# A bucket-sorted adjacency build in a four-layer graph network: sums kept in PSUM at addresses from registers

## The chip, the cores and the metric

One core of a Trainium2 chip runs the whole program in one launch. The metric is the device time of that core in microseconds (us); lower is better.

## What is computed, cut to what matters

The reference is four graph layers over 1250 nodes with 512 features and 40000 edges. Layer 0 needs, three times, the mean of the neighbours, and layer 1 their plain sum; layer 3 weights each edge:

```python
deg = maximum(segment_sum(ones, dst), 1)
h_neigh = segment_sum(h[src], dst) / deg      # L0, three times
agg = segment_sum(h[send], rec)               # L1
agg = segment_sum(feature[src] * edge_w, dst) # L3
```

The kernel turns these into matmuls with two 1250x1250 matrices: the count matrix (how many edges go from s to d) and the weight matrix (the sum of their weights). This change is about how the two matrices are made from the edge list.

## The kernel before, in words

Nodes are cut into 10 tiles of 125, so a matrix has 100 blocks (buckets) of 125x125; edges are laid out as 125 partitions by 320 columns. The kernel is written stage by stage: inside a stage the engines meet at semaphores, and `gate` between stages makes all of them wait for each other (POOL only where `pool=True`). Nothing reorders the instructions: each engine does them as they are written.

- **Ranking** (lines 1152 to 1228) gives every edge a slot: a lane (0 to 127) in one of 412 chunks of 128 slots, a chunk holding edges of one bucket alone. At its end SP stores `counts` and waits for that and for the store of `x` (`x_stored`).
- After it POOL blanks `sums`, the 12.5 MB of both matrices in SBUF (line 1238), which needs the room of `x` and of the working buffers; then `scatter_edges` on POOL writes 320 sets of edge records to DRAM (line 770), for later layers.
- **Sort** (lines 1245 to 1281): for each of the 320 columns DVE makes a one-hot over the chunks (`chunk_hot`, line 1255), one over the lanes (`lane_hot`, 1253) and two lane one-hots times source and destination (`lane_field`, 1257); ACT makes two more from `lane_hot` times the weight's high and low half (1267); PE adds four matmuls of 412 columns (1279). Four buffers are in rotation. The sums are the sorted edges, `slots`.
- **Build** (lines 1292 to 1334): for each chunk DVE makes one-hots of source and destination (1301, 1302), ACT two times the weight (1321, 1322), PE multiplies them in two matmuls of 250 and 125 columns (1332, 1334) into the bank `n % 8`, and DVE reads the chunk's bucket number from SBUF into a register (`value_load`, 1310) and adds the bank to that bucket of `sums` at an address from the register (1315).
- **Split** (lines 1342 to 1372): row by row the weights of `sums` are split into f16 halves on ACT and DVE and stored (`weight_table`, SP, 1369), and the counts copied to `adj`.
- **Reload** (lines 1375 to 1428): `x` comes back from DRAM, the first weights are loaded by SP (`ring.issue`, line 117), the in-degrees are summed by 30 matmuls (1402) and inverted (1393, 1395), and `transposes` makes `xT` and the f16 halves `xs` of `xn` again (428 to 451). Then layer 0 begins with `aggregate` (1413).
- After layer 0's graph part the stage `edges_in` reads the records back (1473), and `gather_counts` on POOL starts 352 single-row gathers (949) that `messages` of layer 2 waits for. The weight matrices are first read in layer 3.

## Time and profile before

| | |
|---|---|
| median of 3 runs | 4838.83 us (4837.63 to 4840.38) |
| the profiled execution, its own time | 4839.84 us |
| its span on the core | 4838.0 us |
| PE busy | 3557.1 us (74%), mean clock 0.835 |
| DVE busy | 2390.8 us (49%) |
| ACT busy | 1518.1 us (31%) |
| POOL busy | 1382.4 us (29%) |

The span is the time from the first to the last instruction of the profiled execution; what lies around it is 1.8 us. Busy time leaves out what an engine's queue does itself: loading a register, arithmetic on registers, branches and waits. Such work is shown under the engine's name with a q (DVEq). PEld is the loading of weights into the matmul engine.

### The profile page before, as it was taken

The numbers are of one execution on the slowest core, as the hardware profiler recorded it, in microseconds if no ns is written. First come the engines' busy times: TensorE is split into PE (matmuls) and PEld (weight loads), VectorE is DVE, ScalarE is ACT, GpSimd is POOL, SyncE is SP. The second block draws the span as 40 slices with busy tenths as digits, with TensorE's granted clock in tenths as the row PEclk, the third lists the DMA queues.
The fourth block names the chain that finished last, engine by engine and source line by source line (L and its number), as shares of the span: only waits on it lengthen the run. The fifth ranks groups of instructions, "written<-read, shape, count | busy, mean of one in ns | idle before, by whom it ended". The sixth has DMA issues, their size and how long they took to land.

```text
span 4838.0 us, 52629 instructions
## 1 busy us (share of the span) xinstructions
PE 3557.1 (74%) x16532; PEld 2025.4 (42%) x16532; DVE 2390.8 (49%) x5462; ACT 1518.1 (31%) x3213; POOL 1382.4 (29%) x1339
## 2 busy tenths in 40 slices
PE   2766996662888369787997986776872888749994
PEld 1443333331554246445554642222541446426662
DVE  5399998884333653534444013434246112346664
ACT  2202777773111100241231210001411142327773
POOL 1088777700000577730000017774001000010002
PEclk9856995555989579898898999998986888869997
DMA  1000000002000000100001446766003000026664
GB/s 67 22 6 2 4 4 4 4 1 91 18 18 18 30 18 18 36 27 26 18 17 45 142 141 196 199 199 145 18 27 106 25 22 14 1 69 215 228 224 151
DMA packets 174251, 316.36 MB, mean 65 GB/s; under 512 B 37290, under 2 KB 57758, under 8 KB 173680
## 3 DMA queue, kind: packets, MB, share of 16 engines
q1 hardware_dynamic: 100144, 179.71, 11.3%
q0 software_dynamic: 58624, 104.44, 8.8%
q10 hardware_dynamic: 15296, 29.92, 1.7%
q8 instruction: 93, 1.52, 0.1%
q14 instruction: 94, 0.77, 0.1%
HBM read 264.42 MB, written 49.17 MB: 65 GB/s over the span
## 4 chain that ended last, share of the span: by engine, by line
PE 51%; DVE 23%; POOL 7%; issue 5%; DMA 5%; ACT 4%; DVEq 2%; SPq 2%; ACTq 0%; POOLq 0%; PEldq 0%; PEld 0%
PE ps L328 25%; PE ps L337 9%; PE ps L2502 4%; PE ps L1413 4%; DVE lane_field L1257 3%; DVE sums L1315 3%; POOL gathered L1956 3%; PE ps L2008 2%; POOL pair_hot L1160 2%; DMA gathered<-rel_table,index_stage 2%; DVE lane_hot L1253 2%; DVE chunk_hot L1255 2%; DVE chunk_hots L1301 1%; PE ps L2225 1%; PE ps L324 1%
## 5 line engine op out<-in xcount | busy, mean ns | idle before, releaser
L328 PE MATMUL ps<-weights_split,xT 128*125 128x512 f16 (+1 forms) x3240 | 697.6, 376 | 14.8 <-DVEq L267 11.4
L1956 POOL DMA_INDIRECT gathered<-rel_table,index_stage x352 | 359.0, 1020 | 867.6 <-DVE index_stage L1965 769.7
L328 PEld LDWEIGHTS ps<-weights_split,xT 128*125 128x125 f16 x3240 | 436.9, 138 | 263.6 <-issue 33.8
L2008 PE MATMUL ps<-gathered,weighted_hot 128*125 128x512 f32 x704 | 343.1, 635 | 152.4 <-DMA gathered<-rel_table,index_stage 134.4
L770 POOL DMA_INDIRECT edge_table<-record_stage,slot_stage x320 | 385.0, 1203 | 121.9 <-issue 86.3
L949 POOL DMA_INDIRECT count_stage<-count_table,row_stage x352 | 358.9, 1020 | 134.3 <-issue 99.6
L1279 PE MATMUL ps<-chunk_hot,lane_field 125*128 125x412 f16 x1280 | 265.1, 342 | 56.3 <-DVE lane_field L1257 50.6
L1332 PE MATMUL ps<-chunk_hots 128*125 128x250 f16 x412 | 193.5, 470 | 146.6 <-ACT chunk_hots L1322 144.1
L2008 PEld LDWEIGHTS ps<-gathered,weighted_hot 128*125 128x125 f32 x704 | 133.1, 198 | 362.1 <-issue 292.1
L148 DVE TENSOR_TENSOR weights_split<-weights_in,weights_split 128x2048 f16<-128x2048 f32 (+1 forms) x55 | 123.2, 2250 | 293.3 <-ACT weights_split L135 293.3
L337 PE MATMUL ps<-xT,weights_split 128*128 128x417 f16 (+1 forms) x1296 | 242.6, 351 | 27.6 <-DVEq L267 12.7
L1267 ACT ACTIVATE lane_field<-lane_hot,w_high 125x128 f16<-125x128 f16 x320 | 128.5, 402 | 321.1 <-DVE lane_hot L1253 317.7
L2527 DVE TENSOR_TENSOR weights_split<-weights_in,weights_split 128x2048 f16<-128x2048 f32 x72 | 165.1, 2292 | 114.9 <-ACT weights_split L2522 114.9
L526 ACT ACTIVATE rstd<-rstd 125x10 f32<-125x10 f32 x10 | 2.1, 212 | 660.3 <-DVE rstd L555 660.3
L337 PE MATMUL ps<-group_xT,weights_split 128*128 128x256 f16 x1728 | 195.9, 275 | 16.3 <-ACT group_hT L2535 8.2
L1981 DVE TENSOR_TENSOR x<-ps,x 125x512 f32 x88 | 60.9, 692 | 294.1 <-PE ps L2008 294.1
L1315 DVE TENSOR_TENSOR sums<-ps,sums 125x250 f32 x412 | 172.4, 418 | 67.6 <-issue 46.2
L2410 POOL DMA_INDIRECT rel_table<-xn,place x20 | 23.9, 1194 | 614.9 <-SPq L267 609.1
L1321 ACT ACTIVATE chunk_hots<-chunk_hots,slots 128x125 f16<-128x125 f16 x412 | 165.2, 401 | 102.1 <-DVE chunk_hots L1302 101.0
L135 ACT ACTIVATE weights_split<-weights_in 128x2048 f16<-128x2048 f32 (+1 forms) x55 | 102.4, 1871 | 295.7 <-DVEq L1621 150.4
L518 PE MATMUL ps<-ident,xn 125*128 125x125 f32 x360 | 83.8, 406 | 150.4 <-DVE xn L571 125.6
L1279 PEld LDWEIGHTS ps<-chunk_hot,lane_field 125*128 125x128 f16 x1280 | 101.0, 98 | 220.3 <-DVE lane_field L1257 167.3
(506 smaller groups left out, 6786.6 us busy)
## 6 DMA issues: line engine op xcount, KB each, us to landing
weights_in<-in_L_ffn_we SPq DMA_DIRECT2D x72, 1024.0 KB, 5.6
rel_table<-rel_out ACTq DMA_DIRECT2D x80, 250.0 KB
weights_in<-in_L_ffn_W SPq DMA_DIRECT2D x18, 512.0 KB, 4.7
group_rows<-rel_table SPq DMA_DIRECT2D x18, 512.0 KB, 6.1
pick_table<-group_out ACTq DMA_DIRECT2D x18, 512.0 KB, 5.4
weights_in<-in_L_ffn_experts SPq DMA_DIRECT2D x8, 1024.0 KB, 5.8
weights_in<-in_L_gnn_W_rel SPq DMA_DIRECT2D x8, 1024.0 KB, 7.4
weights_in<-in_L_ffn_tv_W SPq DMA_DIRECT2D x16, 512.0 KB, 4.8
```

The source lines that it names most:

```text
L328: last = pe.matmul(dst, srcT[:, a, k, tile_of(t)], w[:, b, k, :], start=start, stop=stop and k == k_blocks - 1 and a == 1)
L337: last = pe.matmul(dst, w[:, a, k, f * 128:(f + 1) * 128], srcT[:, b, k, lo:lo + n], start=k == 0 and a + b == 0, stop=k == k_blocks - 1 a ...
L770: pool.indirect_dma_start(edge_table, bass.IndirectOffsetOnAxis(ap=slot_stage[:, b, j:j + 1], axis=0), record_stage[:, b, j, :], None).the ...
L949: pool.indirect_dma_start(count_stage[:, b, j:j + 1], None, count_table, bass.IndirectOffsetOnAxis(ap=row_stage[:, b, j:j + 1], axis=0)).t ...
L1279: last = pe.matmul(ps[:, f, 0:NCH], lane_field[:, b, f], chunk_hot[:, b], start=n == 0, stop=n == EC - 1)
L1315: dve.tensor_tensor(a, ps[0:TP, n % 8, 0:2 * TP], a, ALU.add).then_inc(added, 1)
L1321: act.activation(hot[:, n % 4, 2], hot[:, n % 4, 1], ACT.Copy, scale=slots[:, 2, n:n + 1])
L1332: pe.matmul(ps[0:TP, n % 8, 0:2 * TP], h[:, 0], h[:, 1:3].rearrange("p a n -> p (a n)"), start=True, stop=False)
L1413: last = pe.matmul(ps[:, b, 0:n], xs[:, part, t, f * 128:(f + 1) * 128], adj[:, t, lo:lo + n], start=t + part == 0, stop=t == NT - 1 and p ...
L1956: pool.indirect_dma_start(got[:, s, j, :], None, table, bass.IndirectOffsetOnAxis(ap=index[:, s, j:j + 1], axis=0)).then_inc(rows_in[s], 16)
L2008: last = pe.matmul(bank(s), hot[:, s, j, :], got[:, s, j, :], start=j == 0, stop=j == GJ - 1)
L2502: last = pe.matmul(bank(4 + t, 128), hT[:, pa, KD * h + k, t * 128:(t + 1) * 128], wd[:, pb, k, :], start=h == 0 and k + pa + pb == 0, sto ...
```

## The change

- The chunks are rounded up to a multiple of 8: 416 instead of 412. `x`, `xT` and `staging` keep their place in SBUF for the whole kernel, so nothing is stored and reloaded; `xs` is made on POOL during the sort. SP no longer waits for the stores at the end of the ranking. The blanking of `sums` is gone.
- The sort makes its one-hots for eight columns at a time, in two buffers: one `tensor_tensor` of 1024 columns for `lane_hot`, eight chunk one-hots as before, and two of 1024 for the fields.
- The build makes the one-hots of eight chunks with two DVE instructions of 2000 columns each. PE reads two registers per chunk, the place in PSUM and the number of bucket pairs that must have been emptied, waits on the latter, and multiplies into PSUM at the former without a start flag, so that chunks of one bucket add up there. A pair of buckets has a bank; ACT copies out each finished pair and writes zeros to the bank, and SP stores each finished row of weights in f32.
- `scatter_edges` starts after the build, `edges_in` and `gather_counts` after layer 0's experts. The split into halves is done by POOL in `split_weights` beside layer 2's relation products, between two new gates.
- The degrees are summed and inverted without a stage of their own, and the second `transposes` is gone.

```diff
-NCH += -NCH % 4
+NCH += -NCH % 8
...
-c_x = ExitStack()
-x = sbuf(c_x, "x", [TP, NT, D])
-def work_buffers(c):
+x = sbuf(ctx, "x", [TP, NT, D])
+xT = sbuf(ctx, "xT", [128, 2, KD, N], F16)
+staging = sbuf(ctx, "staging", [128, 4, D])
+counts = sbuf(ctx, "counts", [TP, NT, NE])
...
+weight_sums = nc.dram_tensor("weight_sums", (N, N), F32, kind="Internal").ap()
...
+def split_weights(c):
+    full = sbuf(c, "weight_full", [TP, 2, N])
+    half = sbuf(c, "weight_half", [TP, 2, 2, N], F16)
...
+    @block.gpsimd
+    def _(pool):
+        def fetch(i):
+            pool.dma_start(full[:, i % 2], weight_sums[tile_of(i), :]).then_inc(full_in[i % 2], 16)
+        fetch(0)
+        for i in range(NT):
+            b = i % 2
+            pool.wait_ge(full_in[b], 16 * (i // 2 + 1))
+            if i >= 2:
+                pool.wait_ge(half_out[b], 16 * (i // 2))
+            pool.tensor_copy(half[:, b, 0], full[:, b]).then_inc(split_chain, 1)
+            pool.wait_ge(split_chain, 2 * i + 1)
+            if i + 1 < NT:
+                fetch(i + 1)
+            pool.tensor_tensor(half[:, b, 1], full[:, b], half[:, b, 0], ALU.subtract).then_inc(split_chain, 1)
+            pool.wait_ge(split_chain, 2 * i + 2)
+            pool.dma_start(weight_table[:, tile_of(i), :].rearrange("a p n -> p a n"), half[:, b]).then_inc(half_out[b], 16)
+        for b in range(2):
+            pool.wait_ge(half_out[b], 16 * (NT // 2))
...
-            dve.tensor_scalar(bucket_of[:], ps[0:1, 5, 0:NCH], float(NB - 1), None, ALU.min)
+            link(dve.tensor_scalar(bucket[:, 0], ps[0:1, 5, 0:NCH], float(NB - 1), None, ALU.min))
+            dve.tensor_scalar(bucket[:, 1], bucket[:, 0], 1, None, ALU.bitwise_and)
+            link(dve.tensor_scalar(bucket[:, 0], bucket[:, 0], 1, None, ALU.arith_shift_right))
+            dve.tensor_scalar(place_of[:, 1], bucket[:, 0], 1.0, None, ALU.add)
+            link(dve.tensor_scalar(bucket[:, 2], bucket[:, 0], 7, None, ALU.bitwise_and))
+            link(dve.tensor_scalar(bucket[:, 2], bucket[:, 2], 512.0, None, ALU.mult))
+            dve.scalar_tensor_tensor(out=place_of[:, 0], in0=bucket[:, 1], scalar=float(2 * TP), in1=bucket[:, 2],
+                                     op0=ALU.mult, op1=ALU.add)
+            dve.tensor_scalar(pair_end[:], last_chunk[0:1, :].rearrange("p (n o) -> p n o", o=2)[:, :, 1],
+                              1.0, None, ALU.add)
         @block.tensor
...
             def _(sp):
                 sp.wait_ge(counts_ready, 1)
                 sp.dma_start(count_table.rearrange("(t p r) o -> p t (r o)", p=TP, r=NE), counts[:]).then_inc(counts_stored, 16)
-                sp.wait_ge(counts_stored, 16)
-                sp.wait_ge(x_stored, 16)
 gate(pool=True)
-c_x.close()
-c_sums = ExitStack()
...
+c_xs = ExitStack()
+xs = sbuf(c_xs, "xs", [TP, 2, NT, D], F16, side="right")
 with ExitStack() as c:
...
         @block.vector
         def _(dve):
-            for n in range(EC):
-                b, col = n % 4, (n % Q) * STEPS + n // Q
...
+            for i in range(STEPS):
+                b = i % 2
+                if i >= 2:
+                    dve.wait_ge(sorted_upto, Q * (i - 1))
+                dve.tensor_tensor(lane_hot[:, b], iota_ch[0:TP, 0:128].rearrange("p (o n) -> p o n", o=1)
+                                  .to_broadcast([TP, Q, 128]),
+                                  lane[:, Q * i:Q * (i + 1)].rearrange("p (q o) -> p q o", o=1)
+                                  .to_broadcast([TP, Q, 128]), ALU.is_equal).then_inc(lane_ready, 1)
+                for q in range(Q):
+                    dve.tensor_scalar(chunk_hot[:, b, q], iota_ch[0:TP, :], chunk[:, Q * i + q:Q * i + q + 1], None,
+                                      ALU.is_equal)
+                dve.wait_ge(lane_ready, i + 1)
                 for f, one in ((0, s_one), (1, d_one)):
-                    last = dve.tensor_scalar(lane_field[:, b, f], iota_ch[0:TP, 0:128], lane[:, n:n + 1],
-                                             one[:, col:col + 1], ALU.is_equal, ALU.mult)
-                last.then_inc(fields_ready, 1)
+                    dve.tensor_tensor(lane_field[:, b, f], lane_hot[:, b],
+                                      of_step(one, i).to_broadcast([TP, Q, 128]), ALU.mult).then_inc(ends_ready, 1)
         @block.scalar
         def _(act):
-            for n in range(EC):
-                b, col = n % 4, (n % Q) * STEPS + n // Q
...
+            for i in range(STEPS):
+                act.wait_ge(lane_ready, i + 1)
+                for q in range(Q):
+                    for f, w in ((2, w_high), (3, w_low)):
+                        last = act.activation(lane_field[:, i % 2, f, q], lane_hot[:, i % 2, q], ACT.Copy,
+                                              scale=of_step(w, i)[:, q])
+                    last.then_inc(weights_ready, 1)
+        @block.gpsimd
+        def _(pool):
+            for t in range(NT):
+                pool.tensor_copy(xs[:, 0, t, :], xn[:, t, :]).then_inc(tokens_high, 1)
+                pool.wait_ge(tokens_high, t + 1)
+                pool.tensor_tensor(xs[:, 1, t, :], xn[:, t, :], xs[:, 0, t, :], ALU.subtract)
         @block.tensor
         def _(pe):
-            for n in range(EC):
-                b = n % 4
...
+            for i in range(STEPS):
+                b = i % 2
+                pe.wait_ge(ends_ready, 2 * i + 2)
+                for q in range(Q):
+                    pe.wait_ge(weights_ready, Q * i + q + 1)
+                    for f in range(4):
+                        last = pe.matmul(ps[:, f, 0:NCH], lane_field[:, b, f, q], chunk_hot[:, b, q],
+                                         start=i + q == 0, stop=i == STEPS - 1 and q == Q - 1)
+                    last.then_inc(sorted_upto, 1)
...
+CB = 8
 with ExitStack() as c:
-    hot = sbuf(c, "chunk_hots", [128, 4, 4, TP], F16)
-    with Stage("ends_hot", "weights_hot", "built", "added") as (block, ends_hot, weights_hot, built, added):
+    hot = sbuf(c, "chunk_hots", [128, 2, CB, 4, TP], F16)
+    sums = sbuf(c, "weight_rows", [TP, 2, N])
...
+        flat = ps[0:TP].rearrange("p b w -> p (b w)")
         @block.vector
         def _(dve):
-            def put_hot(n):
-                b = n % 4
...
+            link = chain(dve, dve_chain)
+            dve.memset(half_one[:], 1.0)
+            dve.memset(hot[:], 0.0).then_inc(hots_blank, 1)
+            for k in range(NCH // CB):
+                b, g = k % 2, slice(CB * k, CB * (k + 1))
+                dve.wait_ge(built, max(CB * (k - 1), 0) + 1)
+                link(dve.tensor_tensor(
+                    hot[:, b, :, 0:2, :], iota_one.rearrange("p (o u n) -> p o u n", o=1, u=1)
+                    .to_broadcast([128, CB, 2, TP]),
+                    slots[:, 0:2, g].rearrange("p f (n o) -> p n f o", o=1).to_broadcast([128, CB, 2, TP]),
+                    ALU.is_equal))
+                dve.tensor_tensor(
+                    hot[:, b, :, 2:4, :], hot[:, b, :, 1:2, :].to_broadcast([128, CB, 2, TP]),
+                    slots[:, 2:4, g].rearrange("p f (n o) -> p n f o", o=1).to_broadcast([128, CB, 2, TP]),
+                    ALU.mult).then_inc(hots_ready, 1)
+        @block.tensor
+        def _(pe):
+            pe.wait_ge(hots_blank, 1)
+            for k in range(8):
+                last = pe.matmul(ps[0:TP, k, 0:4 * TP], hot[:, 0, 0, 0], hot[:, 0, 1].rearrange("p f n -> p (f n)"),
+                                 start=True, stop=True)
+            last.then_inc(built, 1)
             for n in range(NCH):
-                if n + 3 < NCH:
-                    put_hot(n + 3)
...
+                h = hot[:, n // CB % 2, n % CB]
+                if n % CB == 0:
+                    pe.wait_ge(hots_ready, n // CB + 1)
+                at = pe.value_load(place_of[0:1, 0, n:n + 1], min_val=0, max_val=7 * 512 + 2 * TP)
+                pairs_cleared = pe.value_load(place_of[0:1, 1, n:n + 1], min_val=1, max_val=NB // 2)
+                pe.wait_ge(cleared, pairs_cleared)
+                pe.matmul(flat[:, bass.ds(at, 2 * TP)], h[:, 0], h[:, 1:3].rearrange("p a n -> p (a n)"),
+                          start=False, stop=False, skip_group_check=True)
+                pe.matmul(flat[:, bass.ds(at + TP, TP)], h[:, 0], h[:, 3], start=False, stop=True,
+                          skip_group_check=True).then_inc(built, 1)
         @block.scalar
         def _(act):
-            for n in range(NCH):
-                act.wait_ge(ends_hot, n + 1)
...
+            act.sem_inc(cleared, 8)
+            for p in range(NB // 2):
+                i, cols = p // (NT // 2), slice(2 * TP * (p % (NT // 2)), 2 * TP * (p % (NT // 2) + 1))
+                if p % (NT // 2) == 0 and i >= 2:
+                    act.wait_ge(sums_out[i % 2], 16 * (i // 2))
+                if p < NB // 2 - 1:
+                    act.wait_ge(built, act.value_load(pair_end[0:1, p:p + 1], min_val=1, max_val=NCH + 1))
+                else:
+                    act.wait_ge(built, NCH + 1)
+                v = ps[0:TP, p % 8, 0:4 * TP].rearrange("p (a f n) -> p a f n", a=2, f=2)
+                act.activation(adj[:, i, cols].rearrange("p (a n) -> p a n", a=2), v[:, :, 0, :], ACT.Copy)
+                act.activation(sums[:, i % 2, cols].rearrange("p (a n) -> p a n", a=2), v[:, :, 1, :],
+                               ACT.Copy).then_inc(row_ready, 1)
+                act.wait_ge(row_ready, p + 1)
+                act.activation(v.rearrange("p a f n -> p (a f) n"), ones[0:TP, 0:TP].rearrange("p (o n) -> p o n", o=1)
+                               .to_broadcast([TP, 4, TP]), ACT.Copy, scale=0.0).then_inc(cleared, 1)
         @block.sync
         def _(sp):
             for i in range(NT):
-                sp.wait_ge(low_ready, i + 1)
-                sp.dma_start(weight_table[:, tile_of(i), :].rearrange("a p n -> p a n"), half[:, i % 2]
-                             ).then_inc(half_out[i % 2], 16)
+                sp.wait_ge(row_ready, NT // 2 * (i + 1))
+                sp.dma_start(weight_sums[tile_of(i), :], sums[:, i % 2]).then_inc(sums_out[i % 2], 16)
             for b in range(2):
-                sp.wait_ge(half_out[b], 16 * (NT // 2))
-c_sums.close()
-x = sbuf(ctx, "x", [TP, NT, D])
-xT, staging = work_buffers(ctx)
+                sp.wait_ge(sums_out[b], 16 * (NT // 2))
+c_slots.close()
+scatter_edges(0, EC // SC)(block)
+ring_buffers(ctx)
 ring.limit = len(loads)
-x_back = ctx.enter_context(nc.semaphore("x_back"))
+degree_sums, degree_chain = (ctx.enter_context(nc.semaphore(n)) for n in ("degree_sums", "degree_chain"))
...
-    with Stage("one_ready", "degree_ready", "dve_chain") as (block, one_ready, degree_ready, dve_chain):
...
+    @block.sync
+    def _(sp):
+        ring.issue(sp, ring.used + SLOTS)
+    @block.tensor
+    def _(pe):
+        for b, (lo, n) in enumerate(CHUNKS):
+            for t in range(NT):
+                last = pe.matmul(ps[:, 4 + b, 0:n], half_one[:], adj[:, t, lo:lo + n], start=t == 0, stop=t == NT - 1)
+            last.then_inc(degree_sums, 1)
+    @block.vector
+    def _(dve):
+        for b, (lo, n) in enumerate(CHUNKS):
+            dve.wait_ge(degree_sums, b + 1)
+            dve.tensor_scalar(degree_all[:, lo:lo + n], ps[:, 4 + b, 0:n], 1.0, None, ALU.max
+                              ).then_inc(degree_chain, 1)
+            dve.wait_ge(degree_chain, 2 * b + 1)
+            dve.reciprocal(degree_all[:, lo:lo + n], degree_all[:, lo:lo + n]).then_inc(degree_chain, 1)
+        dve.wait_ge(degree_chain, 6)
...
-    with ExitStack() as c:
-        edges = sbuf(c, "edges", [128, NC, R])
...
     c_xs.close()
     layernorm_T(x, xn, xT)
                 op0=ALU.mult, op1=ALU.add)
         expert_products(first["L0_exp"], I["L0_ffn_experts"], "vector", add_expert)
+    with ExitStack() as c:
+        edges = sbuf(c, "edges", [128, NC, R])
...
+    gather_counts(0, NC // SC)(block)
     xs = sbuf(c_adj, "xs", [TP, 2, NT, D], F16, side="right")
...
 dense(xT, first["L2_self"], x, row="L2_bias", add=x)
 with ExitStack() as c:
     rel_out = sbuf(c, "rel_out", [TP, 4, D])
+    gate(pool=True)
+    split_weights(c)
...
     expert_products(first["L2_rel"], I["L2_gnn_W_rel"], "scalar", stage_rows, store_rows)
+    gate(pool=True)
 messages(rel_table, F_RELSRC, x, None, "L2")
```

## Rows read from the trace of the kernel before

**Rows 1.** Busy time by stretch: us; PE, PEld, DVE, ACT, POOL busy (count); granted clock; DMA share, GB/s.

```profile
438.00:730.00 292.00, 264.94 (x1280) 101.05 (x1280) 291.22 (x1277) 221.36 (x639) 223.83 (x222) 0.99 0.08 4
730.00:1116.00 386.00, 237.23 (x825) 118.64 (x824) 317.62 (x1237) 280.75 (x825) 176.61 (x177) 0.50 0.05 3
1116.00:1174.00 58.00, 0.11 (x1) 0.11 (x2) 18.39 (x16) 18.15 (x15) 0.00 (x0) 0.50 0.29 108
1174.00:1222.00 48.00, 17.91 (x70) 10.93 (x69) 26.11 (x26) 14.47 (x22) 0.00 (x0) 0.61 0.49 141
1222.00:1267.00 45.00, 44.91 (x240) 23.98 (x240) 17.23 (x33) 0.00 (x0) 0.00 (x0) 0.95 0.00 1
...
2655.00:2863.00 208.00, 207.41 (x960) 130.96 (x960) 16.04 (x7) 60.08 (x87) 0.00 (x0) 1.00 0.36 122
```

**Rows 2.** Timeline at the start of the sort: start us, us, engine, line, shapes.

```profile
416.47 20.94 POOL L1238 MEMSET sums<- 125x25000 f32 x1 [10.68 <-SPq L267]
416.49 20.97 DVE L1253 TENSOR_SCALAR lane_hot<-iota_ch,lane 125x128 f16<-125x128 f16 x1 [5.26 <-SPq L267]
```

**Rows 3.** Timeline of DVE in the sort, one column of edges.

```profile
600.10 0.24 DVE L1253 TENSOR_SCALAR lane_hot<-iota_ch,lane 125x128 f16<-125x128 f16 x1
...
600.26 0.31 DVE L1255 TENSOR_SCALAR chunk_hot<-iota_ch,chunk 125x412 f16<-125x412 f16 x1
...
600.49 0.42 DVE L1257 TENSOR_SCALAR lane_field<-iota_ch,lane,s_one 125x128 f16<-125x128 f16 x1
...
600.94 0.24 DVE L1253 TENSOR_SCALAR lane_hot<-iota_ch,lane 125x128 f16<-125x128 f16 x1
```

**Rows 4.** Line 1310 on DVE's queue: count, duration ns min/median/max, first and last start.

```profile
L1310 DVEq TENSOR_LOAD <-bucket_of x412: 297/299/571, 732.1 to 1114.7; - x138
L1310 DVEq FUSED_REGOPS  x412: 190/190/216, 732.7 to 1115.1; - x138
L1310 DVEq SEQ_ASSERT  x412: 23/23/33, 732.9 to 1115.3; - x138
```

**Rows 5.** Timeline of DVE at the end of the build, one of the last chunks.

```profile
1114.69 0.42 DVE L1315 TENSOR_TENSOR sums<-ps,sums 125x250 f32 x1 [0.41 <-DVE sums L1315]
```

**Rows 6.** Chain that ended last, 1115 to 1225 us: start us, us, what.

```profile
1120.33 11.41 DMA weight_table<-weights_half
...
1165.61 7.55 DMA weight_table<-weights_half
...
1187.70 19.05 DMA weights_in<-in_L_gnn_W_neigh
```

**Rows 7.** Line 1115 on DVE, arithmetic on one partition.

```profile
L1115 DVE TENSOR_SCALAR bucket_of<-ps x1: 575/575/575, 257.4 to 257.4; 1x412 int32<-1x412 f32 x1
```

**Rows 8.** Timeline of DVE and POOL in the ranking, before the sort.

```profile
264.41 1.26 POOL L1163 TENSOR_TENSOR kind_hot<-d_tiles,types 125x640 f16<-125x640 f16 x1
...
265.29 1.43 DVE L1173 TENSOR_TENSOR dst_hot<-iota_ch,d_one 125x1000 f16<-125x1000 f16 x1
265.63 2.50 POOL L1160 TENSOR_TENSOR pair_hot<-s_tiles,d_tiles 125x800 f16<-125x800 f16 x1
```

**Rows 9.** Line 2541 on ACT's queue, the same register work there.

```profile
L2541 ACTq FUSED_REGOPS  x26: 37/152/175, 4352.8 to 4753.9; - x26
L2541 ACTq TENSOR_LOAD <-group_expert x18: 281/290/1191, 4352.3 to 4753.6; - x18
L2541 ACTq SEQ_ASSERT  x18: 18/18/29, 4353.0 to 4754.1; - x18
```

**Rows 10.** Timeline of DVE after the degree sums.

```profile
1181.92 1.59 DVE L1393 TENSOR_SCALAR degree_all<-ps 128x417 f32<-128x417 f32 x3 [8.08 <-PE ps L1402]
```

**Rows 11.** Timeline of DVE where layer 0's experts end.

```profile
1951.92 6.03 DVE L550 BATCH_NORM_STATS2 stats<-x 125x6 f32<-125x512 f32 x10 [0.36 <-DVEq L267]
```

**Rows 12.** Lines 770 and 949 on POOL, the scatter and the count gather.

```profile
L770 POOL DMA_INDIRECT edge_table<-record_stage,slot_stage x320: 1183/1191/1429, 438.8 to 959.1; - x160
...
L949 POOL DMA_INDIRECT count_stage<-count_table,row_stage x352: 941/947/3289, 1602.6 to 2109.3; - x176
```

More of the change, by code:

```diff
@@ L1145, in build @@
                 lane_i = sbuf(c2, "lane_i", [TP, EC], I32)
-                counts = sbuf(c2, "counts", [TP, NT, NE])
                 def step_cols(t, i):
@@ L1239, in build @@
[L1239 to L1246 removed]
+        c_adj = ExitStack()
+        adj = sbuf(c_adj, "adj", [TP, NT, N], F16, side="right")
@@ L1290, in build @@
         c_keep.close()
+        CB = 8
         with ExitStack() as c:
-            hot = sbuf(c, "chunk_hots", [128, 4, 4, TP], F16)
-            with Stage("ends_hot", "weights_hot", "built", "added") as (block, ends_hot, weights_hot, built, added):
+            hot = sbuf(c, "chunk_hots", [128, 2, CB, 4, TP], F16)
+            sums = sbuf(c, "weight_rows", [TP, 2, N])
+            sums_out = [ctx.enter_context(nc.semaphore(f"weight_rows_out{b}")) for b in range(2)]
+            with Stage("hots_blank", "dve_chain", "hots_ready", "built", "cleared", "act_chain", "row_ready") as (
+                    block, hots_blank, dve_chain, hots_ready, built, cleared, act_chain, row_ready):
+                flat = ps[0:TP].rearrange("p b w -> p (b w)")
@@ L1655, in build, with _ @@
                 expert_products(first["L0_exp"], I["L0_ffn_experts"], "vector", add_expert)
+            with ExitStack() as c:
+                edges = sbuf(c, "edges", [128, NC, R])
+                with Stage("edges_in", pool=True) as (block, edges_in):
+                    @block.sync
+                    def _(sp):
+                        for b in range(2):
+                            sp.wait_ge(records_out[b], 16 * SC * (EC // SC // 2))
+                        sp.dma_start(edges[:], edge_table.rearrange("(p c) r -> p c r", c=NC)).then_inc(edges_in, 16)
+                    @block.vector
+                    def _(dve):
+                        dve.wait_ge(edges_in, 16)
+                        dve.tensor_copy(count_row[:], edges[:].bitcast(I32)[:, :, F_DSTREL])
+            gather_counts(0, NC // SC)(block)
             xs = sbuf(c_adj, "xs", [TP, 2, NT, D], F16, side="right")
```

146 lines of the change are left out of this document (21 added, 125 removed).

## The prediction, made before the changed kernel ran

> **What bounds the kernel now.** I read the busy times by stretch first [rows 1]. The change touches 416 to 1222 us and places far behind. Three things are to be seen there. In the sort (438 to 730) DVE is busy 291.22 of 292 us; PE has 264.94 us of matmuls at the full clock and is second. In the build (730 to 1116) no engine is full: DVE 317.62, ACT 280.75, PE 237.23 of 386 us, PE at half clock. From 1116 to 1222 nearly nothing computes: transfers and short chains.
>
> The timelines say why. At the start of the sort DVE's first one-hot lasts 20.97 us beside POOL's blanking of the same length [rows 2]. After that a column takes DVE 0.84 us from one `lane_hot` to the next, the 412-wide one-hot 0.23 of it [rows 3]; with POOL's scatter beside it the mean is 292/320 = 0.91. In the build the page's busy times mislead, since they leave out the queues. Each chunk makes DVE's queue load a register (299 ns), do arithmetic (190) and check the bounds (23) [rows 4]. At the end of the stage, where DVE has no one-hots left to make, the adds still follow each other at 0.42 + 0.41 = 0.83 us [rows 5], with 0.41 idle: the queue, serial, is the bound. The mean over the stage is 386/412 = 0.94. Behind it the split is a round of stores of 7.55 to 11.41 us each, and the reload ends on the weights' transfer [rows 6].
>
> **The change, part by part**, against the profiled execution (4839.84 us; 1.0 above the median).
>
> *End of the ranking.* Six more 416-wide instructions on one partition and a short one, each bounded by the 575 ns of its neighbour [rows 7]: +3.6 (at least 3). DVE no longer sits idle 5.26 us for SP's stores, of which a gate's 0.4 stays [rows 2]: -4.9. The store of the counts runs on beside the sort and is wanted by POOL much later.
>
> *Sort.* The blanking goes. A step of eight columns costs DVE three `tensor_tensor` of 1024 and eight chunk one-hots. The nearest row is `dst_hot`, 1000 wide with an f32 operand repeated: 1.43 us, but it began while POOL's `kind_hot` ran until 265.67, and ended at 266.72, so alone it takes 1.05; POOL's next one, begun beside it, is stretched to 2.50 [rows 8]. So 3 x 1.10 + 8 x 0.23 = 5.1 us; with every one-hot at its whole 0.31 and every wide one at 1.46 it would be 6.9. PE has 32 matmuls of 416 columns; `aggregate`'s 240 of 417 take 44.91 us, 0.187 each [rows 1]: 5.99 us. ACT has 16 at its present 221.36/639 = 0.35: 5.5. So PE bounds, 40 x 5.99 = 239.5, plus 5.4 for the first step and 6 for PE's slow clock at the start and for POOL. POOL's share: ten copies and subtractions of 512, about 0.43 us at the blanking's pace and 1.0 at `kind_hot`'s, 15 us in all, hold up DVE's two-input work as in rows 8, but DVE has 0.9 us to spare in a step. In all 251 instead of 313.5: -62.6 (DVE-bound: -25; all POOL hidden: -68).
>
> *Build.* DVE now makes eight chunks with two instructions of 2000, 4.2 us by rows 8, 0.53 a chunk; ACT's three copies per pair of buckets lie beside it, a pair lasting about eight chunks. Neither is the bound. What decides is PE's queue, of which the trace has no register load. From rows 4 and 5, a load with its arithmetic and check is 0.512 us plus three hand-overs of some 0.045, so 0.64, and the rest of the 0.83 (a wait, the address, the issue) is 0.19. PE does two such loads and one wait per chunk, then the address and issue twice: 2 x 0.64 + 0.19 + 0.17 = 1.64 us. ACT's queue is a bit quicker (290 + 152 + 18 ns) [rows 9], which gives 0.55 a load and, with the second issue nearly free, 1.34 us; two whole rounds of 0.83 and a second issue give 1.85. I take 1.64, as rows 4 come from this very loop. The matmuls themselves (0.31 us of array time at half clock for 375 columns) hide under it, and two buffers of eight suffice. 416 x 1.64 = 682 us (557 to 770). PE's wait on `cleared` has every later matmul behind it, but it asks for a bank emptied seven pairs ago, some 90 us, while ACT's copies of a pair, 1000 columns in all, cannot take 2 us even at one column a nanosecond (250 columns take DVE 0.42 in rows 5), so I cost it at nothing; if ACT fell behind, for a row's store not yet out (`sums_out`, 11.41 against a row's 68 us), PE would stand with it. Before it: the copy of the slots 1.4, the blanking of `hot`, eight blank matmuls and the first pair of one-hots, 10 together. Behind it: the last pair's copies and one store of 7.55 to 11.41 [rows 6], 11. Sum 704.6 where build and split took 444 [rows 1]: +260.6.
>
> The Trainium skill (DMA: Bandwidth & Descriptors, Latency and other measured facts) puts a floor of about 600 ns under a register load from memory. By it the loads would cost 250 us more than I count; the 299 and 290 ns of rows 4 and 9 are half of it.
>
> *Reload.* The stage of 48 us [rows 1] shrinks to the 30 degree matmuls, 8.08 us as DVE's wait shows [rows 10]; the reciprocal (cut in three) runs beside `aggregate`'s first units, each some 3.7 us with four banks. The weights are requested at the same moment as the matmuls start; before they landed 33 us after it, behind `x` [rows 6], and 2 MB alone should be there in half that. If not, DVE stands at the splitting and PE behind it: up to +14. I take -39.9.
>
> *Moved POOL work.* The scatter lasted 438.82 to 960, 522 us, beside sort and build; it now starts with layer 0. It is wanted by `edges_in`, now behind the experts, which end at 1951.92 [rows 11], 778 us after the build's end: covered with 200 us to spare. The counts' gathers last 1602.6 to 2109, 512 us with their copies [rows 12]; begun at 1952 they end near 2464, before layer 2's relation products at 2655 [rows 1]. If that cover were gone the new gate would show it one for one. `edges_in` costs the same at either place. `split_weights` has 208 us [rows 1]: per row one transfer in of 11.41, a copy of about 1.05 and a request, 13.5 us, 135 in ten rows; if each row's store is awaited too, 264, +56. I take 0, and 2 for the two gates.
>
> Sum: 3.6 - 4.9 - 62.6 + 260.6 - 39.9 + 2 = +158.8, so 4998.6 by the profiled execution and 4998 against the median.
>
> **Rivals.**
>
> *Cheap registers on PE: faster.* The place is PE's queue in the build, the price 416 times what a chunk costs there. The point where the sign turns is 1.64 - 159/416 = 1.26 us a chunk. If only one of the two loads counts, say because the second overlaps the wait, a chunk is 1.00 and the time 4732; if none does, DVE's 0.53 bounds and it is about 4536. For it: PE's queue is not in any row, and it runs ahead of its array. Against it: two engines show nearly the same serial cost, two loads alone reach 1.10 by the cheaper, and nothing in rows 5 overlapped. Chance 0.20.
>
> *Dear register loads: slower still.* With 0.60 a load, 1.64 + 2 x 0.30 = 2.24 us a chunk, 5248. That is what the skill's floor would give. For it: one of the 412 loads took 571 ns; against it the median. Chance 0.12.
>
> *The moved work loses its cover.* The POOL split, awaited row by row, or the weights' late arrival: +14 to +56, up to 5054. Chance 0.06.
>
> The forecast has 0.62: a chunk between 1.34 and 1.85 us, 4873 to 5086, the sort's bounds adding at most 38 above.
>
> **How the numbers follow.** The range leaves out the faster rival and holds the rest: 4870 to 5260. A measurement of this kernel tells about 0.2% from no change. Faster is the first rival but for its edge, 0.19; the same 0.02; slower the rest, 0.79.
>
> **What would show it.** In the profile after: two TENSOR_LOAD rows on PE's queue, 416 each, at about 290 ns, and the build at about 680 us with PE's `cleared` waits short; the sort at 245 to 255 us with PE busy throughout and `lane_hot` near 1.1 us; no gap between the degree matmuls and `aggregate` over 3 us; POOL done before both late gates. The prediction is wrong if PE's build matmuls follow each other at under 1.26 us, if the sort stays with DVE above 6.1 us a step, or if PE waits in the build for `hots_ready` or `cleared` rather than for its own queue.

## The result, and the profile after

The changed kernel takes 5014.25 us (median of 4 runs, 5012.19 to 5019.38) against 4838.23 us of the kernel before (4834.07 to 4840.38, 4 runs): ratio 1.0365, 95% interval 1.035 to 1.038. It is 176 us slower; the forecast was 4998. The profiled execution has a span of 5017.7 us, 179.7 more than before's, at a mean clock of 0.819.

Read by stages, between the gates of the two traces:

| stretch | before | after | difference | prediction |
|---|---|---|---|---|
| up to the sort | 416.5 | 414.2 | -2.3 | -1.3 |
| sort | 314.1 | 244.1 | -70.0 | -62.6 |
| build and split, then build alone | 442.7 | 703.5 | +260.8 | +260.6 |
| reload, then degree sums | 48.7 | 8.3 | -40.4 | -39.9 |
| layer 2's relation products | 208.1 | 240.4 | +32.3 | 0 |
| all the rest, two gates among it | | | -1 | +2 |

The build again, first by busy time in stretches (us; PE, PEld, DVE, ACT, POOL busy with count; granted clock; DMA share, GB/s) of sort, build and relation products:

```profile
443.00:646.00 203.00, 202.93 (x1151) 109.79 (x1152) 193.93 (x397) 171.26 (x574) 0.00 (x0) 1.00 0.00 1
676.00:1345.00 669.00, 234.32 (x820) 129.03 (x820) 228.71 (x102) 60.79 (x147) 496.12 (x388) 0.50 0.09 11
```
```profile
2803.10:3043.50 240.40, 217.18 (x960) 132.69 (x960) 16.05 (x7) 60.31 (x87) 54.82 (x40) 0.96 0.49 158
```

Against [rows 1], the sort is now PE's (202.93 of 203 us), and in the build PE, DVE and ACT are each busy for about a third of the time or less; POOL's 496 us is the scatter, for which nobody waits. So what fills 669 us? PE's queue, which busy time leaves out. These rows take the place of [rows 4] (count, duration in ns min/median/max, first and last start):

```profile
L1379 PEldq TENSOR_LOAD <-place_of x416: 294/302/1185, 675.9 to 1352.2; - x139
L1379 PEldq FUSED_REGOPS  x416: 151/151/172, 676.5 to 1352.5; - x139
L1379 PEldq SEQ_ASSERT  x416: 18/18/24, 676.7 to 1352.7; - x139
...
L1380 PEldq TENSOR_LOAD <-place_of x416: 294/302/1367, 676.8 to 1352.8; - x139
```

And this is the group of the first build matmul on the page (busy us, mean ns, then idle before it and what ended it):

```profile
L1382 PE MATMUL ps<-chunk_hots 128*125 128x250 f16 x416 | 193.3, 465 | 445.1 <-issue 445.1
```

All 445 us of idle time before the 416 matmuls end with "issue": no other engine's semaphore ended any of it. DVE's side says the same from the other end, 427.1 us of its idle time before line 1358 being ended by PE's matmuls. The array waits for its own queue, which does two loads, two bounds checks, a wait and two addresses for each chunk. Two chunks in the timeline, 1.58 us apart:

```profile
1241.43 0.47 PE L1382 MATMUL ps<-chunk_hots 128*125 128x250 f16 x1 [0.99 <-issue]
1241.69 0.31 PE L1384 MATMUL ps<-chunk_hots 128*125 128x125 f16 x1
...
1243.01 0.46 PE L1382 MATMUL ps<-chunk_hots 128*125 128x250 f16 x1 [1.01 <-issue]
```

The sort's first three steps, in the chain that ended last (start us, us, what):

```profile
415.36 4.75 DVE chunk_hot L1296 x8
420.12 3.63 DVE lane_field L1300 x2
423.75 2.09 DVE lane_hot L1291
...
443.07 203.40 PE ps L1328 x1152
```

Until 443 DVE sets the pace, and slowly: `lane_hot` takes 2.09 us here and has a median of 1.23 over the sort. From 443 on it is PE, at 203.40/1152 = 0.177 us a matmul.

The degree sums and `aggregate` follow each other without a gap, where [rows 6, 10] had transfers and short chains:

```profile
1354.87 6.73 DMA weight_sums<-weight_rows
1362.09 8.00 PE ps L1428 x30
1370.09 15.03 PE ps L1447 x85
```

Last, the term that the prediction lacked, again in the chain that ended last, during layer 2's relation products:

```profile
2814.51 16.73 DMA rel_table<-rel_out
...
2843.35 17.43 DMA rel_table<-rel_out
...
2882.73 16.62 DMA rel_table<-rel_out
...
2927.00 115.88 PE ps L329 x528
```

Here ACT stores the products from four buffers (`rel_out`), and a store takes up to 17 us while POOL's split moves its own 12.5 MB. ACT waits for a buffer, and PE for ACT. From 2927, when the split has ended, PE runs 528 matmuls without a break. The core's transfers ran at 191 GB/s up to there and at 123 behind it:

```profile
2803.10:2927.00 123.90, 101.32 (x432) 59.96 (x432) 9.17 (x4) 26.86 (x37) 54.82 (x40) 0.94 0.62 191
2927.00:3043.00 116.00, 115.86 (x528) 72.73 (x528) 6.88 (x3) 32.95 (x50) 0.00 (x0) 0.99 0.36 123
```

### The profile page after: what moved, and what is told of

The parts are those of the page before. It is cut to its first block, busy times and chain, and to the rows that moved or that the text cites. A ratio compares the mean times of both kernels' runs of the same rounds, so it can differ in the third digit from the quotient of the medians.

```text
span 5017.7 us, 50989 instructions
## 1 busy us (share of the span) xinstructions
PE 3528.2 (70%) x16508; PEld 2058.4 (41%) x16508; DVE 2203.5 (44%) x3465; ACT 1240.6 (25%) x2504; POOL 1548.3 (31%) x1398
## 4 chain that ended last, share of the span: by engine, by line
PE 56%; issue 13%; DVE 12%; POOL 6%; DMA 6%; ACT 3%; SPq 2%; DVEq 1%; ACTq 0%; POOLq 0%; PEldq 0%; PEld 0%
PE ps L329 23%; PE ps L338 9%; PE ps L1328 4%; PE ps L1382 4%; PE ps L2537 4%; PE ps L1447 4%; POOL gathered L1988 3%; PE ps L2040 2%; DMA rel_table<-rel_out 2%; POOL pair_hot L1198 2%; DMA gathered<-rel_table,index_stage 2%; PE ps L2260 1%; PE ps L325 1%; DVE stats L551 1%; POOL kind_hot L1201 1%
## 5 line engine op out<-in xcount | busy, mean ns | idle before, releaser
L329 PE MATMUL ps<-weights_split,xT 128*125 128x512 f16 (+1 forms) x3240 | 709.3, 380 | 37.8 <-ACT rel_out L2053 22.5
L771 POOL DMA_INDIRECT edge_table<-record_stage,slot_stage x320 | 479.9, 1500 | 121.9 <-issue 86.3
L1358 DVE TENSOR_TENSOR chunk_hots<-iota_ch,slots 128x2000 f16<-128x2000 f16 x52 | 116.7, 2243 | 430.5 <-PE ps L1384 427.1
L1382 PEld LDWEIGHTS ps<-chunk_hots 128*125 128x125 f16 x416 | 75.3, 181 | 551.4 <-issue 551.4
L1328 PE MATMUL ps<-chunk_hot,lane_field 125*128 125x416 f16 x1280 | 230.3, 343 | 17.2 <-DVE lane_field L1300 17.2
L2537 PE MATMUL ps<-weights_split,group_hT 128*128 128x512 f16 x864 | 189.7, 379 | 0.1
L338 PEld LDWEIGHTS ps<-xT,weights_split 128*128 128x128 f16 x1296 | 129.3, 100 | 141.0 <-issue 28.8
L338 PEld LDWEIGHTS ps<-group_xT,weights_split 128*128 128x128 f16 x1728 | 169.7, 99 | 42.4 <-ACT group_hT L2570 9.3
```

What stands on the lines that cost most here:

```text
L329: last = pe.matmul(dst, srcT[:, a, k, tile_of(t)], w[:, b, k, :], start=start, stop=stop and k == k_blocks - 1 and a == 1)
L338: last = pe.matmul(dst, w[:, a, k, f * 128:(f + 1) * 128], srcT[:, b, k, lo:lo + n], start=k == 0 and a + b == 0, stop=k == k_blocks - 1 a ...
L771: pool.indirect_dma_start(edge_table, bass.IndirectOffsetOnAxis(ap=slot_stage[:, b, j:j + 1], axis=0), record_stage[:, b, j, :], None).the ...
L1328: last = pe.matmul(ps[:, f, 0:NCH], lane_field[:, b, f, q], chunk_hot[:, b, q], start=i + q == 0, stop=i == STEPS - 1 and q == Q - 1)
L1382: pe.matmul(flat[:, bass.ds(at, 2 * TP)], h[:, 0], h[:, 1:3].rearrange("p a n -> p (a n)"), start=False, stop=False, skip_group_check=True)
L2537: last = pe.matmul(bank(4 + t, 128), hT[:, pa, KD * h + k, t * 128:(t + 1) * 128], wd[:, pb, k, :], start=h == 0 and k + pa + pb == 0, sto ...
```

## The experiments

Each kernel is the changed one with one edit, unless it says otherwise. All were timed against the kernel before in the same session (4842.71 us for the first four, 4838.15 for the next four, 4838.04 for the last); "over after" and "under after" mean against 5014.25. The first two of these medians lie 4.6 us apart, so a difference of a few microseconds against after is not clear of noise.

**A third register load per chunk.**

```diff
+                        pe.value_load(place_of[0:1, 1, n:n + 1], min_val=1, max_val=NB // 2)
                         pairs_cleared = pe.value_load(place_of[0:1, 1, n:n + 1], min_val=1, max_val=NB // 2)
```

> The queue theory: PE's queue is serial, and a checked register load costs a chunk its whole 0.65 us (0.302 load, 0.151 arithmetic, 0.018 check and the hand-overs between them). A third, unused load per chunk then makes a chunk 1.63 + 0.65 = 2.28 us, the build 950 us and the whole 5014 + 270 = 5285 us. The rival, that the register work lies beside the matmuls and a chunk's 1.63 us comes from the matmuls at addresses from registers or from the semaphores: the time stays within 20 us of 5014.

Measured: 5285.69 us in one run, 271 over after. The build stage grew from 703.5 to 973.1 us, 0.648 us for each of 416 chunks; the prediction had 0.64 for a load with its check, taken from DVE's queue [rows 4, 5]. The loads themselves last as long as before, and there is one more row of them:

```profile
L1380 PEldq TENSOR_LOAD <-place_of x416: 294/302/1493, 676.5 to 1621.2; - x139
```

A register load on PE's queue is serial with everything else there, and nothing hides it.

**The wait on `cleared`, and its load, once for eight chunks.**

```diff
-                        pairs_cleared = pe.value_load(place_of[0:1, 1, n:n + 1], min_val=1, max_val=NB // 2)
-                        pe.wait_ge(cleared, pairs_cleared)
+                        if n % CB == 0:
+                            last_of_set = place_of[0:1, 1, n + CB - 1:n + CB]
+                            pairs_cleared = pe.value_load(last_of_set, min_val=1, max_val=NB // 2)
+                            pe.wait_ge(cleared, pairs_cleared)
```

> The second load and the wait on it are made once for eight chunks, for the pair of the set's last chunk. The queue theory: seven of eight second loads go, 0.65 x 364 = 237 us; a chunk is 1.06 us, the build 466 us and the whole near 4777 us, faster than the kernel before. The rival of a bound by matmuls: within 20 us of 5014. A second rival, that the stricter wait makes PE stand for emptied banks: between 4777 and 5014, with idle time in front of the first matmul of a set that ends with ACT.

Measured: 4773.83 us (4767.93 to 4784.54), ratio to before 0.987 (0.984 to 0.989). The build stage is 459.5 us, 244 less. This one edit turns the change from 3.7% slower to 1.3% faster, which is little but clear of noise.

```profile
L1382 PEldq TENSOR_LOAD <-place_of x52: 293/299/1217, 677.4 to 1102.8; - x52
```

The loads of the second register are 52 instead of 416. The wait for a later chunk's number costs nearly nothing: PE's matmuls of line 1384 waited 4.0 us, in 4 places, for ACT's clearing.

**The place loaded without arithmetic and check.** `value_load` of line 1379 is replaced by a load that leaves both out.

```diff
-                        at = pe.value_load(place_of[0:1, 0, n:n + 1], min_val=0, max_val=7 * 512 + 2 * TP)
+                        at = nc.values_load(place_of[0:1, 0, n:n + 1], engines=[pe.engine], min_val=0, max_val=7 * 512 + 2 * TP,
+                                            skip_runtime_bounds_check_because="bucket is clamped to 99 on DVE")
```

> The load of the place loses its bounds check; the value is clamped on DVE already. If arithmetic and check are serial parts of the load, 0.151 + 0.018 us and two hand-overs of about 0.06 go, 0.29 us a chunk, 120 us in all: near 4894 us. If the arithmetic serves the address and stays, only 0.08 us a chunk goes: near 4981 us.

Measured: 4898.77 us (4898.0 to 4901.32), ratio 1.012 (1.010 to 1.014), 115 under after. The build stage is 117.5 us shorter, 0.28 us a chunk. The load itself is as before, and its two companions have gone from the trace:

```profile
L1379 PEldq TENSOR_LOAD <-place_of x416: 294/302/1740, 675.3 to 1233.8; - x139
```

So of 0.65 us, the load has 0.30, the arithmetic and check with their hand-overs 0.28, and the rest is the load's own hand-over.

**The split moved to layer 0's experts**, between two gates there; the gate ahead of the relation products goes, and POOL uses one buffer of halves instead of two, as there is no room for both.

```diff
+                gate(pool=True)
+                c_split = ExitStack()
+                split_weights(c_split)
                 expert_products(first["L0_exp"], I["L0_ffn_experts"], "vector", add_expert)
+                gate(pool=True)
+                c_split.close()
...
-            gate(pool=True)
-            split_weights(c)
```

> The POOL split of the weight matrix moves from layer 2's relation products to layer 0's experts, which store nothing. The traffic theory: the relation stage took 240 us instead of 208 because each rel_out store landed 10 to 17 us after its issue beside the split's transfers; without them it is back at 208 and the whole is 5014 - 32 + 2 = 4984 us, the experts of layer 0 as long as before to within 5 us. The rival, that POOL's copies hold DVE's weight splits by the port they share, or that the gates cost it: the 32 us move to layer 0's experts, or stay, and the time stays near 5014.

Measured: 4988.32 us (4986.97 to 4991.65), ratio 1.031 (1.029 to 1.033), 26 under after. In the changed kernel the idle time of ACT before `rel_out` is ended 40 times by a store, and here by PE alone; of the two rows below the first is the changed kernel's:

```profile
  DMA rel_table<-rel_out: 109.0, 40
  PE ps L329: 67.2, 35
```

The same list with the split moved:

```profile
  PE ps L329: 144.0, 74
```

The relation products take 209 us again, as before the change:

```profile
2804.00:3013.00 209.00, 207.41 (x960) 130.96 (x960) 16.04 (x7) 60.34 (x87) 0.00 (x0) 1.00 0.37 122
```

Layer 0's experts, which read weights but store nothing of their own in that stretch, take the split's transfers without loss: 212.6 us between their gates, where the changed kernel needs 213.1.

```profile
1883.00:2095.00 212.00, 209.66 (x960) 131.88 (x960) 75.05 (x86) 11.46 (x6) 55.68 (x40) 0.99 0.27 79
```

POOL does the same copies there (55.68 us busy), so the rival that the copies cost the 32 us falls. The total traffic is also lower, 79 GB/s against 191 beside the relation products: whether it is the missing stores or the lighter traffic that makes this place free was not separated.

**The sort by column again**, with the code of lines 1245 to 1281 of the kernel before; the blanking stays gone and the scatter behind the sort.

```diff
-                            for q in range(Q):
-                                dve.tensor_scalar(chunk_hot[:, b, q], iota_ch[0:TP, :], chunk[:, Q * i + q:Q * i + q + 1], None,
-                                                  ALU.is_equal)
...
+                        dve.tensor_scalar(lane_hot[:, b], iota_ch[0:TP, 0:128], lane[:, n:n + 1], None,
+                                          ALU.is_equal).then_inc(lane_ready, 1)
+                        dve.tensor_scalar(chunk_hot[:, b], iota_ch[0:TP, :], chunk[:, n:n + 1], None, ALU.is_equal)
```

> The kernel after the change with the sort of the kernel before put back: each of the 320 columns makes its own one-hots with scalars on VectorE; the blanking of the record stays gone, the scatter stays behind the sort, and POOL still makes xs beside the sort's start. Theory (the one-hots of eight at a time are worth 269 - 231 us, by the plain columns of before at 0.84 us each against the 244 us sort of after): 320 x 0.84 = 269 plus what POOL costs VectorE at the start, up to 12: the sort takes 269 to 281 instead of 244 us, and the kernel 5039 to 5051. Rival (the 70 us that the sort lost came from the blanking and the scatter that no longer lie beside it, and TensorE or VectorE would have kept the same pace by column): within 5 us of the kernel after, 5014.

Measured: 5060.2 us (5059.24 to 5062.74), ratio 1.046 (1.044 to 1.048), 46 over after. The sort lasts 284.9 us, 3.9 over the upper end of what was expected. DVE's `lane_hot` instructions follow each other at 0.845 us, but the first seven, beside POOL's `xs`, at 2.04 to 3.40: that is 12.5 us more, so `xs` costs this sort 12.5 us, and 320 x 0.845 + 12.5 = 283. Of the 70 us that the sort lost, the one-hots of eight at a time account for 41. The other 29 are a balance: the trace of before has 20.6 us for the first column beside the blanking and 0.912 us a column beside the scatter, 21 us over 0.845 in all, and `xs` takes 12.5 of these 42 back.

**`xs` made behind the sort**, ahead of the scatter; PE waits for it before the degree sums.

```diff
-                @block.gpsimd
-                def _(pool):
-                    for t in range(NT):
-                        pool.tensor_copy(xs[:, 0, t, :], xn[:, t, :]).then_inc(tokens_high, 1)
...
+        @block.gpsimd
+        def _(pool):
+            for t in range(NT):
+                pool.tensor_copy(xs[:, 0, t, :], xn[:, t, :]).then_inc(xs_high, 1)
...
+                pe.wait_ge(xs_ready, NT)
```

> The kernel after with one step moved: POOL makes xs behind the sort, ahead of the scatter, instead of beside the sort's first steps. Theory: in the trace of after the sort's first three steps wait for VectorE's one-hots (VectorE's eight take 4.75 us there) and TensorE keeps its pace from 443 us only; against three steps at 5.65 us that is some 12 us, and it is POOL's xs that slows VectorE. The sort then takes about 232 instead of 244 us and the kernel 5002 (4999 to 5006); what POOL does later hides under the build. Rival (the slow first steps are the clock and the filling of the two buffers, not POOL): 5014 within 3.

Measured: 5008.28 us (5005.55 to 5016.18), ratio 1.035 (1.033 to 1.037). The sort is 9.5 us shorter (234.6), and PE sets the pace from 420 instead of 443:

```profile
414.90 1.23 DVE lane_hot L1291
416.16 4.21 ACT lane_field L1309 x14
420.37 217.31 PE ps L1321 x1216
```

That POOL's work was what slowed DVE is shown by the edit, which moves nothing else: PE's pace is reached 23 us earlier, and DVE is no longer in the chain behind its first instruction. But 2 us come back at the build's start, where the same `xs` now stretches the first wide one-hots from 2.24 to between 2.53 and 3.19 us, and the spans differ by only 3.2 us at the end. The kernel's 5008 lies between what was expected (4999 to 5006) and what the rival gave (5011 to 5017), and its interval overlaps that of after: the sort's gain is shown and the kernel's is not.

**The edits together**: wait once for eight chunks, place unchecked, split moved, `xs` behind the sort.

```diff
-                        at = pe.value_load(place_of[0:1, 0, n:n + 1], min_val=0, max_val=7 * 512 + 2 * TP)
+                        at = nc.values_load(place_of[0:1, 0, n:n + 1], engines=[pe.engine], min_val=0, max_val=7 * 512 + 2 * TP,
+                                            skip_runtime_bounds_check_because="bucket is clamped to 99 on DVE")
+                        if n % CB == 0:
...
+                split_weights(c_split)
...
+                pe.wait_ge(xs_ready, NT)
```

> Four steps together: the second register load of each chunk only once for eight chunks, the place loaded as VectorE left it (address worked out by VectorE, no check of the bound on TensorE's queue), the split of the weights moved to the experts of layer 0, xs behind the sort. If the four are independent, the sum of what each measured or is expected to alone: 5014 - 240 (the waits) - 116 (the place) - 26 (the split) - 12 (xs) = 4620. Their floor is VectorE: two wide instructions of 2.24 us for eight chunks are 0.56 us a chunk, and the chunk would take 0.99 - 0.28 = 0.71, so TensorE's queue still decides. Rival (at that pace something else ends the wait, ScalarE's emptying or VectorE's one-hots): the build stays over 0.85 us a chunk and the kernel over 4665.

Measured: 4613.5 us (4608.72 to 4618.11), ratio 0.954 (0.952 to 0.956). By what each edit measured alone, 240, 115, 26 and 6 us, the four would give 4627; together they gave 13 us more than that, so they are independent to 0.3%. The build stage is 340.8 us, 0.752 a chunk, and the rival (over 0.85) falls.

**And the places of a set in one call**:

```diff
-                        at = nc.values_load(place_of[0:1, 0, n:n + 1], engines=[pe.engine], min_val=0, max_val=7 * 512 + 2 * TP,
-                                            skip_runtime_bounds_check_because="bucket is clamped to 99 on DVE")
+                        if n % CB == 0:
+                            _, places = nc.values_load_multi_w_load_instructions(
+                                place_of[0:1, 0, n:n + CB], engines=[pe.engine], min_val=0, max_val=7 * 512 + 2 * TP,
+                                skip_runtime_bounds_check_because="bucket is clamped to 99 on DVE")
+                        at = places[n % CB]
```

> As c2_faster_build, and the eight places of a set are fetched by one call for several registers ahead of the set. Theory one (a register load's 0.3 us is a round trip, and one instruction fetches the eight): seven in eight of the 416 loads go, down to VectorE's 0.56 us a chunk: 4620 - 416 x 0.15 = about 4558 (4540 to 4575). Rival (the call is eight loads all the same, or an instruction's time grows with the registers it fills): 4620, within 10 of c2_faster_build.

Measured: 4549.28 us (4540.25 to 4549.72), ratio 0.940 (0.938 to 0.941), 289 us faster than the kernel before and the fastest of all.

```profile
L1372 PEldq TENSOR_LOAD <-place_of x52: 587/592/2555, 668.3 to 910.2; - x52
```

One instruction fills eight registers in 592 ns where eight would take 8 x 298. Within a set the chunks now follow each other at PE's own pace, 0.31 us at half clock:

```profile
801.26 0.42 PE L1380 MATMUL ps<-chunk_hots 128*125 128x250 f16 x1
...
801.57 0.41 PE L1380 MATMUL ps<-chunk_hots 128*125 128x250 f16 x1
```

The mean is 0.588 us, and DVE, at 0.56 a chunk, is busy 215.68 of 230 us: the bound has moved to it, as expected.

```profile
670.00:900.00 230.00, 133.84 (x779) 120.23 (x780) 215.68 (x98) 60.65 (x147) 196.86 (x110) 0.51 0.13 27
```

**Each row of weight sums stored twice.** This one is about something the trace of after shows and nobody had foreseen. Some register loads take 0.5 to 1.37 us. There are 33 of them on PE's queue, in nine bunches, and all lie within 8 us behind one of SP's stores of a row (line 1410). The timeline at one of them, with the array's idle time in brackets:

```profile
1082.36 0.25 SPq L1410 DMA_DIRECT2D weight_sums<-weight_rows  x1
1082.63 0.47 PE L1382 MATMUL ps<-chunk_hots 128*125 128x250 f16 x1 [0.99 <-issue]
...
1085.02 0.47 PE L1382 MATMUL ps<-chunk_hots 128*125 128x250 f16 x1 [1.81 <-issue]
...
1087.62 0.47 PE L1382 MATMUL ps<-chunk_hots 128*125 128x250 f16 x1 [2.03 <-issue]
...
1089.50 0.46 PE L1382 MATMUL ps<-chunk_hots 128*125 128x250 f16 x1 [1.31 <-issue]
```

```diff
                         sp.dma_start(weight_sums[tile_of(i), :], sums[:, i % 2]).then_inc(sums_out[i % 2], 16)
+                        sp.dma_start(weight_sums_again[tile_of(i), :], sums[:, i % 2]).then_inc(sums_out[i % 2], 16)
```

> The kernel after the change with one transfer doubled: SyncE stores each finished row of weight sums (0.61 MB) a second time, into a table that nothing reads. In the trace of after all 33 register loads on TensorE's queue that took over 0.5 us (up to 1.37, where the rest take 0.31) fell within 8 us behind one of these ten stores, and the chunks there came 0.52 us further apart, 19 us in all over 36 chunks. Theory (the store in flight is what holds the loads up): twice the bytes in flight, so about twice the slow loads (55 to 70) and 19 us more: 5033 (5028 to 5040). Rival (the slow loads come with the end of a row for another reason, such as ScalarE's waits or code loading): about 33 slow loads, 5014 within 3.

Measured: 5051.14 us (5048.15 to 5056.98), ratio 1.044 (1.043 to 1.046), 37 over after; 58 slow loads, each behind a store and up to 2.14 us long.

```profile
L1381 PEldq TENSOR_LOAD <-place_of x416: 294/304/2137, 677.9 to 1381.0; - x139
```

The rival, no change, falls: a store out of SBUF in flight holds the register loads up. The size was expected too small. The build stage is 33 us longer (736.4 us). Of this some 26 are between chunks: the stretches behind the stores cost 45 us in all, where they cost 19, as the slow stretch is twice as long (up to 12.2 us behind a store and not 6.5) and loads in it are slower. Another 5 are the end of the stage, where SP waits for the last two stores instead of one (6.73 us in after):

```profile
1383.29 11.98 DMA weight_sums_again<-weight_rows
```

Which part of the way the two share was not tried.

## Why the prediction came out as it did

*The build.* The mechanism held, and the sum came out close because its errors cancel. The load was costed on another engine's rows, 299 ns for 302 measured, and a load with its check at 0.64 us for 0.648 (the third load). The chunk's 1.64 us was 1.63 on average: 1.584 apart from the stores, and 19 us in all behind them, of which the prediction knew nothing. Two loads of 0.648 leave 0.29 of the 1.584 for the wait, the two addresses and the two issues, where the prediction had 0.19 + 0.17: 30 us too dear in 416 chunks, against 7 too cheap for the loads and the 19 it did not know. It had 682 us for the chunks, and 676.1 passed between the first and the last. Of what lies around them, the start was too small: 19.3 us pass from the gate to the first chunk, where the prediction's sum holds 11.4, because the blanking of `hot` (6.72 us), the eight blank matmuls (3.3), the first one-hots (4.5) and PE's first loads come one behind the other. The end took 8.2, not 11. The sum is 703.5 for 704.6, and before's stretch was 442.7 and not 444, so the +260.6 for +260.8 is luck in part. The bound for `cleared` held as well: no wait for it is in the rows.

The Trainium skill (DMA: Bandwidth & Descriptors, Latency and other measured facts) gives a floor of about 600 ns for `tensor_load`, the profile's TENSOR_LOAD. The trace does not agree: the median is 302 ns, and only loads beside a store reach 600. An estimate from the Trainium skill's figure would make the build some 250 us longer than it is.

*The sort.* Right in its bound from 443 us on, and too dear by 7.4 us, with terms off in opposite directions. PE's matmul takes 0.177 us and not the 0.187 of `aggregate`'s stretch, which had its start in it, with a granted clock of 0.70 in the first 8 us: 40 x 32 x 0.010 = 13 us less. POOL's `xs` was costed inside the 6 us for "PE's slow clock at the start and for POOL", on the argument that DVE had 0.9 us to spare in a step; it has none beside POOL, where a step is 8.8 to 10.5 us, and the cost is 12.5 (by the columns of the sort by column) or 9.5 (by moving `xs` away). So for the first three of the 40 steps the prediction's own sign of being wrong, DVE above 6.1 us a step, was there. Nor was there 0.9 us to spare later: DVE is busy 193.93 of 203 us, 5.4 in a step of PE's 5.65. The 1.05 us read from [rows 8] as `dst_hot` alone was too low, as `lane_hot` alone takes 1.23 and a one-hot of 2000 in the build 2.24, not 2.1.

*The moved work: the step that failed.* "I take 0" for `split_weights` was argued from time alone: 135 us of POOL's work under 208 us of products. POOL was indeed done long before the gate, at 2927 of 3048. What it took was not time but the transfers' pace, and the one who paid was ACT, whose stores of `rel_out` came back after 10 to 17 us: +32.3 in this stage, which is back at 209 when the split stands elsewhere, with 26 off the whole. The rival for this place named POOL's being late as its mechanism, which did not happen.

*The scatter.* The prediction had it start with layer 0. The text on the change has it start after the build. There is no gate for POOL in front of the build, so it started right behind the sort and ended inside the build:

```profile
L771 POOL DMA_INDIRECT edge_table<-record_stage,slot_stage x320: 1182/1187/3267, 659.4 to 1288.9; - x160
```

Nothing hung on it: the build was PE's queue's. The gathers of counts ended at 2606, under layer 1 and 2 as expected.

*The reload* came out as worked (8.3 us, no wait of PE for weights), so the arrival of weights as a part of the third rival is out.

*The rivals.* Cheap registers on PE is refuted by the third load: it costs its whole 0.648 us. Its point of change, 1.26 us a chunk, agrees with the runs: at a mean of 1.35 (place unchecked) the kernel was slower than before by 1.2%, and at 1.04 (wait once for eight) faster by 1.3%. Dear loads fall with the 302 ns. The sum, 158.8, lacks 20.9 of the profiled execution's 179.7: +32.3 for the split's traffic, -7.4 for the sort, and the rest small.

## What to carry to other kernels

An address or a wait value from a register costs the queue of the engine that reads it, serially, 0.3 us for the load and 0.3 for its check; do it once per group and not per item, and load several registers at a time. Where there is a choice of engine, the one with the most queue time left should have it; no run here tried that. Busy time does not show this: look for "issue" as what ends an engine's idle time, and for the q rows of its line. And when work is moved under a stage that "covers" it, compare its transfers with those that the stage waits for, not its duration with the stage's.

## What the hardware showed that was not expected

- A register load takes 302 ns on PE's queue, within 4% of DVE's and ACT's [rows 4, 9], and one that fills eight registers 592.
- Register loads slow to between 0.5 and 1.4 us while a store of 0.6 MB out of SBUF is in flight, and to 2.1 us with two.
- POOL's copies and two-input operations stretch DVE's wide two-input work (1.23 to between 2.1 and 2.2 us), and are stretched in turn: `record_stage`'s copy takes 0.23 us alone and 2.28 beside DVE's one-hot of 2000.
